# A decoder layer on one core: the first batch's small steps on VectorE, the first half of the query heads turned by DMA in batches 2 and 3, and all orders written anew

## The chip, the cores and the metric

The kernel runs on one core of one Trainium2 chip. Its time is the device time of a whole execution in microseconds (us). In three runs the kernel before took 338.31, 338.74 and 339.48 us; the median is 338.74 us. A separate execution was profiled: it took 339.31 us, of which the span from the first to the last instruction is 336.6 us.

The engines are called as in the profile: PE (TensorE), DVE (VectorE), ACT (ScalarE), POOL (GpSimd) and SP (SyncE, which here only issues DMAs).

## The reference

One decoder layer over 4 batches of 256 tokens with 256 channels, in float32. Three blocks stand behind each other, each on a layer norm of the running x and each added to x:

```python
x = x + attn(layernorm(x), w_attn, w_proj, norm_w)        # 16 query heads, 4 key/value heads, width 16, rotary, causal, rms norm of the output
x = x + xattn(layernorm(x), ctx_2048, ...)                # 16 heads over 256 context tokens, q and k with rms norm over all 256 channels
x = x + ffn(layernorm(x), ...)                            # 8 experts of 176, top 2 of a softmax, and a shared part of 352
```

Of the cross attention only the image half has keys, since the context has 256 tokens and the cut between image and text lies at 257. The feed-forward block computes all experts for all tokens: `silu(x @ gate) * (x @ up)`, times the token's weight for the expert (0 where it isn't among its two), times the down weights.

## The kernel before, in words

**Tiles.** Tokens lie on 128 partitions in two tiles (`TT = 2`) or, turned, in the free dimension. A float32 product is made of three products of a high and a low part (`product`, L1058 to L1066): high x high, high x low, low x high. Weights arrive by DMA in 20 pieces in a double buffer `stage`; ACT rounds the high part and POOL subtracts it to get the low part (`weight`, L575 and L715). Queries and keys of a head are stored as six blocks of 16 bfloat16 columns (three parts each of 8 bits, placed so that one product gives all cross terms): ACT writes the high blocks (`q_hi`), POOL or DVE subtracts (`q_rest`, L503), ACT writes the middle blocks (`q_mid`), and POOL or DVE writes the rest (`q_low`, L511).

**Turning the heads.** The stack of 16 heads, tokens on partitions, has to be turned so that the 96 columns lie on partitions (`QT`). For a group of 4 heads PE makes 8 transposes (`self_T`, `x_T`, `unstack`, L1105 to L1122) and DVE or ACT copies the bank (L494). Where SP has a step `self_D` or `x_D`, a DMA transpose of 8 heads and one token tile takes their place (`turn`, L554 to L564): number 0 is the first token tile of heads 0 to 7, 1 that of heads 8 to 15, 2 and 3 the second token tile of each. The kernel before does numbers 1 and 3 in batches 1 to 3, so the second half of the heads; the first half is turned on PE. The keys of the cross attention (`ctx_D`) are all turned by DMA.

**Attention.** For each head PE makes the scores once for the row maximum (`self_m`, `x_m`; DVE reduces them, L904 and L906). POOL cuts the maxima in three parts (L767), PE turns them (`self_nm`, `x_nm`), DVE copies, and a DMA puts them under the queries in `QT` (L541). Then the scores are made again with the maximum subtracted (`self_s`, `x_s`), ACT takes the exponential into one of 5 buffers (L654), PE multiplies four heads by the values (`self_v`, `x_v`), DVE copies (L500), PE turns back (`self_o`, `x_o`), DVE divides, PE turns again (`self_y`, `x_y`), and the projection follows.

**Feed-forward.** 14 chunks of 128 rows (the last has 96). For chunk n: `F` on PE (12 matmuls), tanh on ACT (L676), two passes on DVE (`Fa` L1027, `Fb` L1032), for expert chunks the token weight on POOL (`M`, L765), the high part on ACT (`A`, L690), the low part on POOL (`A`, L759), and the down product `D` on PE (L1281). A chunk that belongs to the shared part has no `M`.

**The order.** Nothing is scheduled at run time. The table `PLAN` (L42 to L149) lists for each engine its steps with their batch behind the dot, and each engine does them in that order, waiting on semaphores. Batches overlap by it: self attention of batches 1 and 2 stands among the cross attention of batch 0. `BANKS` gives each result on PE one of seven PSUM banks. `warm` steps on PE are fillers: matmuls of 512 columns whose result nobody reads (L1284 to L1292), as many as `WARM` says at each place.

## Time and profile before

| | |
|---|---|
| median of 3 runs | 338.74 us |
| profiled execution | 339.31 us |
| its span | 336.6 us |
| PE busy | 317.5 us (94%) |
| DVE, ACT, POOL busy | 241.8, 193.2, 187.2 us |
| chain that ended last, by engine | PE 66%, DVE 16%, POOL 8%, issue 5% |

A busy PE is the time in which the profile sees a matmul in work; the 77 recorded fillers count as busy too. The chain that ended last is followed back from the last instruction, at each step to what released it. The tenths say how full each fortieth of the span is, so a PE digit below 9 is a place where PE waited; they don't say whether the matmuls there were fillers.

### The profile page before, as it was taken

The numbers are of one execution on the slowest core, as the hardware profiler recorded it, in microseconds if no ns is written. First come the engines' busy times: TensorE is split into PE (matmuls) and PEld (weight loads), VectorE is DVE, ScalarE is ACT, GpSimd is POOL, SyncE is SP. The second block draws the span as 40 slices with busy tenths as digits, with TensorE's granted clock in tenths as the row PEclk, the third lists the DMA queues.
The fourth block names the chain that finished last, engine by engine and source line by source line (L and its number), as shares of the span: only waits on it lengthen the run. The fifth ranks groups of instructions, "written<-read, shape, count | busy, mean of one in ns | idle before, by whom it ended". The sixth has DMA issues, their size and how long they took to land.

```text
span 336.6 us, 8098 instructions
## 1 busy us (share of the span) xinstructions
PE 317.5 (94%) x2945; PEld 264.0 (78%) x2946; DVE 241.8 (72%) x645; ACT 193.2 (57%) x434; POOL 187.2 (56%) x328
## 2 busy tenths in 40 slices
PE   6999789897999999899999999999999999999993
PEld 2578557564567788577988999789998889999993
DVE  5489499569949979995977899845996737455431
ACT  2554973787594497376558754675337644453441
POOL 5776789939657534304635684443245326554663
PEclk9999999999899999999999999999999999999999
DMA  7423268245331404005410201112200000000000
GB/s 259 143 64 100 75 175 187 80 121 144 95 83 46 94 35 64 2 5 64 95 35 2 64 2 35 36 31 64 62 4 4 33 2 0 2 2 32 3 0 31
DMA packets 40587, 19.99 MB, mean 59 GB/s; under 512 B 33004, under 2 KB 38860, under 8 KB 40548
## 3 DMA queue, kind: packets, MB, share of 16 engines
q1 hardware_dynamic: 39072, 17.35, 20.7%
q10 hardware_dynamic: 1476, 2.14, 1.8%
q8 instruction: 23, 0.38, 0.5%
q14 instruction: 16, 0.13, 0.1%
HBM read 10.37 MB, written 1.05 MB: 34 GB/s over the span
## 4 chain that ended last, share of the span: by engine, by line
PE 66%; DVE 16%; POOL 8%; issue 5%; ACT 3%; DMA 2%; POOLq 0%; DVEq 0%; ACTq 0%
PE bank L1063 27%; PE bank L1281 10%; PE bank L1205 7%; DVE mx L904 5%; PE bank L1145 3%; DVE mx L906 3%; PE bank L1086 2%; PE bank L1120 2%; PE bank L1182 2%; PE bank L1183 2%; DVE xn L829 2%; PE bank L1176 2%; PE bank L1268 2%; PE bank L1292 1%; PE bank L1178 1%
## 5 line engine op out<-in xcount | busy, mean ns | idle before, releaser
L654 ACT ACTIVATE prob<-bank 128x384 f32<-128x384 f32 (+1 forms) x128 | 62.0, 552 | 20.1 <-PE bank L1183 9.8
L759 POOL TENSOR_TENSOR act_l<-stage,act_h 128x256 fp32r<-128x256 f32 (+1 forms) x56 | 41.1, 738 | 36.1 <-ACT act_h L690 36.1
L765 POOL TENSOR_TENSOR stage<-stage 128x256 f32<-128x256 f32 x44 | 32.5, 739 | 25.4 <-DVE stage L1032 19.6
L1027 DVE SCALAR_TENSOR_TENSOR stage<-stage,bank 128x256 f32<-128x256 f32 (+1 forms) x56 | 23.2, 416 | 30.0 <-ACT stage L676 29.5
L906 DVE TENSOR_REDUCE mx<-bank 128x2 f32<-128x512 f32 x64 | 40.7, 679 | 1.2 <-PE bank L1145 1.2
L690 ACT CAST act_h<-stage 128x256 fp32r<-128x256 f32 (+1 forms) x56 | 22.6, 407 | 28.0 <-POOL stage L765 13.3
L676 ACT ACTIVATE stage<-bank 128x256 f32<-128x256 f32 (+1 forms) x56 | 21.5, 387 | 28.8 <-PE bank L1063 14.5
L1281 PE MATMUL bank<-wd_h,act_h 128*128 128x256 f32 (+1 forms) x112 | 33.9, 303 | 1.8 <-POOL act_l L759 1.8
L904 DVE TENSOR_REDUCE mx<-bank 128x3 f32<-128x384 f32 x64 | 31.9, 550 | 4.6 <-PE bank L1135 4.5
L1063 PE MATMUL bank<-fT_h,wg_h 128*128 128x256 f32 (+1 forms) x112 | 33.9, 303 | 0.2 <-DVE mx L906 0.2
L1281 PE MATMUL bank<-wd_l,act_h 128*128 128x256 f32 (+1 forms) x112 | 31.6, 282 | 0.0
L1281 PE MATMUL bank<-wd_h,act_l 128*128 128x256 f32 (+1 forms) x112 | 31.5, 282 | 0.0
L1063 PE MATMUL bank<-fT_l,wg_h 128*128 128x256 f32 (+1 forms) x112 | 31.4, 280 | 0.0
L1063 PE MATMUL bank<-fT_h,wg_l 128*128 128x256 f32 (+1 forms) x112 | 31.4, 280 | 0.0
L1063 PE MATMUL bank<-fT_h,wu_l 128*128 128x256 f32 (+1 forms) x112 | 31.3, 280 | 0.0
L1063 PE MATMUL bank<-fT_h,wu_h 128*128 128x256 f32 (+1 forms) x112 | 31.3, 279 | 0.0
L1063 PE MATMUL bank<-fT_l,wu_h 128*128 128x256 f32 (+1 forms) x112 | 31.2, 279 | 0.0
L1281 PEld LDWEIGHTS bank<-wd_h,act_h 128*128 128x128 f32 (+1 forms) x112 | 21.1, 189 | 3.6 <-ACT act_h L690 2.5
L1032 DVE SCALAR_TENSOR_TENSOR stage<-stage,bank 128x256 f32<-128x256 f32 (+1 forms) x56 | 23.0, 414 | 1.1
L500 DVE COPY oT<-bank 128x256 f32<-128x256 f32 x32 | 13.4, 419 | 13.4 <-PE bank L1205 12.9
L1063 PEld LDWEIGHTS bank<-fT_h,wg_h 128*128 128x128 f32 (+1 forms) x112 | 20.9, 187 | 1.3 <-issue 0.6
L1145 PE MATMUL bank<-KT_x,QT 96*128 96x256 bf16 x128 | 20.3, 280 | 1.3 <-DVE mx L906 1.0
(190 smaller groups left out, 986.4 us busy)
## 6 DMA issues: line engine op xcount, KB each, us to landing
stage<-in_wg SPq DMA_DIRECT2D x4, 442.0 KB, 4.2
stage<-in_wu SPq DMA_DIRECT2D x4, 440.0 KB, 3.4
stage<-in_wd SPq DMA_DIRECT2D x4, 384.0 KB, 3.1
x_res<-in_x SPq DMA_DIRECT2D x4, 256.0 KB, 7.7
rot<-in_ctxT ACTq DMA_DIRECT2D x4, 256.0 KB, 2.7
out<-x_res SPq DMA_DIRECT2D x4, 256.0 KB, 2.2
rows<-in_rows ACTq DMA_DIRECT2D x1, 896.0 KB, 7.0
stage<-in_w_attn SPq DMA_DIRECT2D x1, 384.0 KB, 3.7
```

The source lines that it names most:

```text
L654: A.activation(prob[:, prob_turn[kind + "_s", b, h], 0:width], banks[kind + "_s", b, h][:, 0:width], ACT.Exp, scale=HD ** -0.5)\
L690: A.copy(act_p[0][0:r, m % 2], act[0:r, m % 2]).then_inc(ah_ready.sem, 1)
L759: L.tensor_tensor(act_p[1][0:r, m % 2], act[0:r, m % 2], act_p[0][0:r, m % 2], ALU.subtract).then_inc(al_ready.sem, 1)
L765: L.tensor_tensor(act[:, n % 2], act[:, n % 2], cb[:, c // 2 % 2, c % 2 * S:(c % 2 + 1) * S], ALU.mult).then_inc(fc_ready.sem, 1)
L904: ins = V.tensor_reduce(mx[:, :, h], ps[:, 0:3 * P].rearrange("p (b k) -> p b k", k=P), AX.X, ALU.max)
L906: ins = V.tensor_reduce(mx[:, 0:TT, h], two(ps[:]), AX.X, ALU.max)
L1027: V.scalar_tensor_tensor(part, part, 1.0, g, ALU.add, ALU.mult).then_inc(fa_ready.sem, 1)
L1032: V.scalar_tensor_tensor(part, part, 0.5, u, ALU.mult, ALU.mult).then_inc(fb_ready.sem, 1)
L1063: ins = e.matmul(out, lhs[i][:, c, lcols], rhs[j][:, c, rcols], start=n == 0, stop=n == len(todo) - 1, skip_group_check=True)
L1145: ins = e.matmul(banks["x_m", b, h][:, t * S:(t + 1) * S], QT[0:SW, h, tile(t)], KT_x[0:SW, h, :], start=True, stop=True, skip_group_check ...
L1205: ins = e.matmul(o, v, p, start=kt == 0, stop=kt == TT - 1, skip_group_check=True, tile_position=(0, VW * j))
L1281: ins = e.matmul(two(Y[:])[:, t], act_p[ai][0:r, m % 2, tile(t)], wd[wi][0:r, c, :], start=m == 0 and t == 0 and i == 0, stop=m == NCH - 1 ...
```

## The change

1. **First batch.** Four kinds of small steps go from POOL to DVE for batch 0: the low part of the first weight piece (`W0.0`), the sum of the rotary parts (`rot`), `q_rest` and `q_low` of both token tiles. The same for the low part of the last two chunks of the last batch (`A12.3`, `A13.3`).
2. **Turning.** SP gets `self_D` and `x_D` numbers 0 and 2 in batches 2 and 3. Eight groups on PE (`self_T0`, `self_T1`, `x_T0`, `x_T1` of batches 2 and 3; 64 transposes) and their eight copies (4 on DVE, 4 on ACT) go.
3. **Chunks.** The second chunk of the shared part is now the last of each batch. An expert chunk was last before.
4. **Weights and context.** The pieces of the context's keys and values are loaded ahead of those of the projection and the cross queries. The context of batch 0 lands in `oT` and no longer waits for the rotation.
5. **Ends.** The last addition and the store are made by token tile; the other batches' too. ACT makes a copy of one element ahead of its first DMA issue.
6. **Orders.** `PLAN`, `BANKS` and `WARM` are new. There are 16 places with 99 fillers where there were 6 with 78.

```diff
     "tensor": """
-        warm0.0 ln0_T.0 warm1.0 qkv0.0 qkv1.0 warm2.0 self_T0.0 self_Tk.0 self_T1.0 ...
+        warm0.0 ln0_T.0 warm1.0 qkv0.0 qkv1.0 warm2.0 self_Tk.0 self_T0.0 self_T1.0 ...
...
-WARM = (12, 8, 23, 12, 15, 8,)
+WARM = (12, 9, 18, 3, 7, 3, 2, 3, 6, 15, 4, 2, 8, 3, 2, 2,)
...
-CHUNKS = [NCH - 1] + list(range(NEC, NCH - 1)) + list(range(NEC))
+CHUNKS = [NCH - 1] + list(range(NEC, NCH - 2)) + list(range(NEC)) + [NCH - 2]
...
+        def context_of(b):
+            return ctxT if b else oT[:, 0:KC]
...
         def values_out(kind, copy, e):
             def step(b, g):
                 e.wait_ge(*banks.ready(kind + "_v", b, g))
+                if (kind, b, g) == ("self", 0, 0):
+                    e.wait_ge(*cl_ready(b, 1))
...
             def store(b):
-                sp.wait_ge(*x3_ready(b, 1))
-                sp.dma_start(out_v[b], x[:, b]).then_inc(out_done.sem, 16)
+                for t in range(TT):
+                    sp.wait_ge(*x3_ready(b, t + 1))
+                    sp.dma_start(out_v[b][:, t], x[:, b, t]).then_inc(out_done.sem, 16)
...
+            e.wait_ge(warm_ready, 1)
+            A.copy(small[:, 7:8], prob[:, 0, 0:1])
             program("scalar", {
...
-                "W": weight, "ctx": context_low, "qkv": rotated, ...
+                "W": weight_low(e, L), "ctx": context_low, "qkv": rotated(e, L), ...
...
-                "qkv": qkv, "ctx_k": ctx_keys, ...
+                "qkv": qkv, "W": weight_low(e, V), "rot": rotated(e, V), "A": act_low(e, V), "ctx_k": ctx_keys, ...
```

`weight_low`, `rotated` and `act_low` are the three functions that POOL had, now taking the engine, with a wait that keeps their counts in order across the two engines.

**The first batch.** POOL before, from the low part of the first weight piece on; `rot` is the rotated queries and keys, `stack` the blocks of the queries, `stack_k` those of the keys:

```order
L719 TENSOR_TENSOR wqkv_l<-stage,wqkv_h 128x2x192 x2
L719 TENSOR_TENSOR wp_l<-stage,wp_h 128x2x128 x2
L724 TENSOR_TENSOR rot<-rot 128x320 x2
L508 TENSOR_TENSOR rot<-rot,stack 128x256
L508 TENSOR_TENSOR rot<-rot,stack_k 128x64
L508 TENSOR_TENSOR rot<-rot,stack 128x256
L508 TENSOR_TENSOR rot<-rot,stack_k 128x64
L516 TENSOR_TENSOR stack<-rot,stack 128x16x16 x2
L516 TENSOR_TENSOR stack_k<-rot,stack_k 128x4x16 x2
```

DVE now, from the second token tile's rotary products to the copies of the turned heads:

```order
L872 TENSOR_TENSOR rot<-bank,rope_c 128x320
L874 TENSOR_TENSOR rot<-bank,rope_s 128x160 x2
L877 COPY V_s<-bank 128x4x16
L541 TENSOR_TENSOR rot<-rot 128x320
L515 TENSOR_TENSOR rot<-rot,stack 128x256
L1061 MEMSET V_x 128x32
L1063 TENSOR_TENSOR rows<-rows 128x256
L515 TENSOR_TENSOR rot<-rot,stack 128x256
L523 TENSOR_TENSOR stack<-rot,stack 128x16x16 x2
L915 COPY KT_s<-bank 96x1024
L499 COPY QT<-bank 96x1024 x2
```

The rotation's sum and the query passes moved to DVE; the key passes (`stack_k`) stayed on POOL. The keys are now turned and copied ahead of the queries.

**The cross attention of batch 0 on PE.** L1120 turns heads, L1205 is `x_v`, L1133 to L1135 are the maxima's products of batch 2. Before, from the end of the projection of batch 1 on:

```order
L1063 MATMUL bank<-wp_h,xT_l 128x256
L1120 MATMUL bank<-identb,stack 96x128 x8
L1205 MATMUL bank<-prob,V_x 17x256 x8
L1133 MATMUL bank<-mask_q,identb 128x2x128
L1134 MATMUL bank<-KT_s,QT 128x128
L1135 MATMUL bank<-KT_s,QT 128x256
L1182 MATMUL bank<-QT,KT_x 128x256
```

Now, from the last scores (L1205 of the new file) on; L1227 is `x_v`, L1314 the filler:

```order
L1205 MATMUL bank<-QT,KT_x 128x256
L1314 MATMUL bank<-identb 128x512 x2
L1227 MATMUL bank<-prob,V_x 17x256 x8
L1314 MATMUL bank<-identb 128x512 x8
L1227 MATMUL bank<-prob,V_x 17x256 x8
L1155 MATMUL bank<-mask_q,identb 128x2x128
L1156 MATMUL bank<-KT_s,QT 128x128
L1157 MATMUL bank<-KT_s,QT 128x256
L1108 MATMUL bank<-ident,xn 128x128 x4
```

The maxima of batch 2 began among the scores of batch 0; they now begin behind the last `x_v`, and fillers stand between the steps of `x_v`.

**SP's queue there.** Before, from the second placing of cross maxima of batch 0 on (L541 places maxima, L536 loads weights, L563 turns):

```order
L541 DMA QT<-mT 3x8x256
L536 DMA stage<-in_wd 128x256
L563 DMA_TRANSPOSE QT<-stack 128x8x128 x2
L536 DMA stage<-in_wd 96x256
L541 DMA QT<-mT 3x8x256
L563 DMA_TRANSPOSE KT_x<-stack 128x8x128 x4
```

Now (L574, L569 and L597 are the same three):

```order
L574 DMA QT<-mT 3x8x256
L597 DMA_TRANSPOSE QT<-stack 128x8x128
L569 DMA stage<-in_wd 128x256
L597 DMA_TRANSPOSE QT<-stack 128x8x128 x3
L569 DMA stage<-in_wd 96x256
L597 DMA_TRANSPOSE KT_x<-stack 128x8x128 x4
L574 DMA QT<-mT 3x8x256 x2
```

Two transposes of the queries of batch 2 became four (numbers 0, 1, 2, 3), and the placing of batch 2's first maxima stands behind the four of the context.

## Rows read from the trace of the kernel before

**Rows 1.** The page, parts 1 and 2: busy time, then busy tenths of PE by slice.
```profile
PE 317.5 (94%) x2945; PEld 264.0 (78%) x2946; DVE 241.8 (72%) x645; ACT 193.2 (57%) x434; POOL 187.2 (56%) x328
...
PE   6999789897999999899999999999999999999993
```

**Rows 2.** Windows: us, busy time (instructions) of PE, PEld, DVE, ACT, POOL; clock; DMA.
```profile
160.00:180.00 20.00, 20.00 (x212) 17.69 (x211) 15.67 (x44) 12.01 (x30) 9.72 (x18) 1.00 0.24 55
...
320.00:337.00 17.00, 11.46 (x94) 10.90 (x92) 4.90 (x11) 5.01 (x13) 8.36 (x12) 0.99 0.04 15
```

**Rows 3.** Timeline: start, length, engine, line, operation; fillers, then a group of turned heads.
```profile
11.93 5.14 PE L1292 MATMUL bank<-prob 128*128 128x512 bf16 x22
...
185.96 1.05 PE L1120 MATMUL bank<-identb,stack 128*96 128x128 bf16 x16
186.83 0.36 PE L1281 MATMUL bank<-wd_h,act_h 128*128 128x256 f32 x1
```

**Rows 4.** Timeline of the first batch, PE, DVE and POOL, 6 to 20.2 us.
```profile
6.08 1.48 DVE L829 TENSOR_SCALAR xn<-x_res,mv,rstd 128x256 f32<-128x256 f32 x2 [1.19 <-POOL rstd L735]
...
11.16 0.49 DVE L851 TENSOR_TENSOR rot<-bank,rope_c 128x320 f32<-128x320 f32 x1 [1.54 <-PE bank L1063]
...
12.16 0.48 DVE L851 TENSOR_TENSOR rot<-bank,rope_c 128x320 f32<-128x320 f32 x1
12.19 2.11 POOL L724 TENSOR_TENSOR rot<-rot 128x320 f32<-128x320 f32 x2 [0.44 <-DVE rot L853]
...
16.14 1.30 POOL L516 TENSOR_TENSOR stack<-rot,stack 128x256 bf16<-128x256 f32 x2
...
17.49 0.65 PE L1120 MATMUL bank<-identb,stack 128*96 128x128 bf16 x8 [0.42 <-POOL stack L516]
...
19.84 0.27 PE L1133 MATMUL bank<-mask_q,identb 128*128 128x256 bf16 x1
...
20.12 0.27 PE L1133 MATMUL bank<-mask_q,identb 128*128 128x256 bf16 x1
```

**Rows 5.** Two lines of DVE: lengths in ns, min/median/max.
```profile
L829 DVE TENSOR_SCALAR xn<-x_res,mv,rstd x24: 399/408/1206, 6.1 to 285.5; 128x256 f32<-128x256 f32 x24
...
L508 DVE TENSOR_TENSOR kr<-kr,stack x8: 412/420/1012, 72.4 to 233.6; 128x256 f32<-128x256 f32 x8
```

**Rows 6.** The line of the DMA transposes: issue in ns, then landing.
```profile
L563 SPq DMA_TRANSPOSE QT<-stack x14: 1232/1286/2472, 39.9 to 236.0; - x14
...
DMA to landing us min/median/max: 2.7/2.8/4.6
```

**Rows 7.** Timeline of ACT, 90 to 98 us, and of PE at 100.89 us.
```profile
90.29 0.62 ACT L662 CAST xT_h<-bank 128x512 fp32r<-128x512 f32 x1
...
94.17 0.41 ACT L646 ACTIVATE rows<-bank 128x256 bf16<-128x256 f32 x1
...
94.90 1.02 ACT L494 COPY QT<-bank 96x1024 bf16<-96x1024 bf16 x1
95.79 2.56 ACT L654 ACTIVATE prob<-bank 128x512 f32<-128x512 f32 x5
...
100.89 1.06 PE L1205 MATMUL bank<-prob,V_x 128*17 128x256 f32 x16
```

**Rows 8.** Fillers at 85 us (timeline), and the windows there.
```profile
85.03 3.08 PE L1292 MATMUL bank<-identb 128*128 128x512 bf16 x8
...
85.20:87.90 2.70, 2.70 (x9) 0.96 (x7) 2.70 (x5) 0.13 (x1) 2.70 (x3) 0.59 0.02 5
```

**Rows 9.** Timeline of the last two chunks.
```profile
327.87 0.28 PE L1063 MATMUL bank<-fT_h,wu_l 128*128 128x256 f32 x1
...
330.15 0.73 POOL L765 TENSOR_TENSOR stage<-stage 128x256 f32<-128x256 f32 x1
...
331.40 0.72 POOL L759 TENSOR_TENSOR act_l<-stage,act_h 128x256 fp32r<-128x256 f32 x1 [0.52 <-ACT act_h L690]
...
332.26 0.36 PE L1281 MATMUL bank<-wd_h,act_h 128*128 128x256 f32 x1 [0.99 <-POOL act_l L759]
```

More of the change, by code:

```diff
@@ new lines @@
+        self_s15.0 self_Tk.1 self_v3.0 self_m0.1 self_m1.1 self_m2.1 self_m3.1 self_m4.1 self_o0.0 self_o1.0 self_m5.1 self_m6.1 self_m7.1 self_m8.1
+        self_m9.1 self_m10.1 self_y.0 ctx_k.1 self_m11.1 self_m12.1 self_m13.1 self_m14.1 self_nm0.1 self_proj.0 self_m15.1 warm5.0 ln0_T.2 warm6.0
+        self_s0.1 self_s1.1 self_s2.1 qkv0.2 qkv1.2 self_s3.1 self_nm1.1 self_s4.1 self_s5.1 self_v0.1 self_s6.1 self_s7.1 ln1_T.0 self_s8.1 self_s9.1
+        self_s10.1 self_s11.1 self_v1.1 xq.0 self_s12.1 self_s13.1 self_v2.1 self_s14.1 self_s15.1 warm7.0 self_v3.1 self_Tk.2 self_o0.1 self_o1.1
@@ new lines @@
+        warm8.0 self_y.1 x_T0.0 x_T1.0 x_m0.0 x_m1.0 x_m2.0 self_proj.1 x_m3.0 x_m4.0 x_m5.0 x_m6.0 x_m7.0 x_m8.0 x_m9.0 x_m10.0 x_m11.0 x_m12.0
+        x_m13.0 x_m14.0 x_nm0.0 x_m15.0 warm9.0 x_s0.0 x_s1.0 x_s2.0 x_s3.0 x_s4.0 x_s5.0 x_nm1.0 x_s6.0 x_s7.0 x_v0.0 warm10.0 x_s8.0 x_s9.0 x_s10.0
+        x_s11.0 x_s12.0 x_v1.0 x_s13.0 x_s14.0 x_s15.0 warm11.0 x_v2.0 warm12.0 x_v3.0 self_m0.2 ln0_T.3 self_m1.2 x_o0.0 x_o1.0 self_m2.2 self_m3.2
+        self_m4.2 qkv0.3 qkv1.3 self_m5.2 x_y.0 self_m6.2 ctx_v.1 self_m7.2 self_m8.2 x_proj.0 self_m9.2 ctx_k.2 self_m10.2 self_nm0.2 self_m11.2
@@ L1035, in ffn_add @@
                 e.wait_ge(*down_done(b, NCH))
-                V.tensor_tensor(x[:, b], two(Y[:]), x[:, b], ALU.add).then_inc(x3_ready.sem, 1)
+                for t in range(TT):
+                    V.tensor_tensor(x[:, b, t], two(Y[:])[:, t], x[:, b, t], ALU.add).then_inc(x3_ready.sem, 1)
             def cross_constants(b):
```

259 lines of the change are left out of this document (131 added, 128 removed).

## The prediction, made before the changed kernel was run

> **What bounds the kernel now.** I read the page's busy times first, then PE's tenths, then windows, then the timeline at the few places where PE isn't full. PE is busy for 317.5 of 336.6 us, and from the eighteenth slice on (143 us) every digit is 9 but the last, which is 3 [rows 1]. A window there is full to the end: 20.00 of 20 us, while DVE has 15.67 and ACT 12.01 us [rows 2]. So from about 145 us until the tail the kernel is as long as the matmuls that are left, and a step taken off PE there is worth its whole length. Ahead of that PE has digits of 6 to 9, and of what counts as busy some is filler: 22 recorded fillers lie in the 5.14 us from 11.93 us on, one each 0.22 us when the modelled length of the last is left out [rows 3]. Of the 78 fillers 12 run before the first useful matmul. In this first part the chain through DVE, ACT and POOL decides, and PE gains nothing from having less to do. The tail is the third part: 11.46 busy us in the last 17 [rows 2].
>
> The sum is made against the profiled execution, 339.31 us with a span of 336.6 us (2.7 us lie around it); the median of the runs is 338.74 us, 0.57 less. I take the same difference off the median.
>
> **The change, part by part.**
>
> *Turned heads.* A group of 8 transposes takes (186.83 - 185.96) / 2 = 0.44 us of PE [rows 3]. Eight groups go: 3.5 us. Two of them (self attention of batch 2) stood among the scores of batch 0's cross attention, where PE wasn't the limit, and I count them at nothing there. The other six stand in the full part: 6 x 0.44 = -2.6 us. What hid the copies of a group was other PE work; they free DVE and ACT and nothing waits for that. What comes instead is late: two DMA issues of 1.29 us and a landing of 2.8 us [rows 6], 5.4 us from the low parts of the queries to a turned half. In the new order other batches' work must cover this. For the cross queries of batches 2 and 3 and the self queries of batch 3 many steps of `PLAN` stand between `q_low` or `xq_low` and the first maximum (for the self queries of batch 3 the start of batch 0's feed-forward block and the cross attention of batch 1), so I count no wait. The cost without that cover is a rival below.
>
> *Self queries of batch 2, the one place without slack.* SP does `self_D1.2` ahead of `self_D2.2`, and 1 waits for the last scores of batch 0 since it overwrites their half of `QT`. So the first half too is whole only two issues and a landing after them. That is why no maximum of batch 2 can fill the scores of batch 0 any more: eight of them (`self_m0` to `self_m7`) stood ahead of the end of the last `x_v` of batch 0, and now none does. The other useful steps of PE ahead of that point are the same but for the two turned groups. Call it point M: 100.89 us plus about 1.0 us, so 101.9 us before [rows 7]. A maximum takes 0.28 us of PE (19.84 to 20.12 us) [rows 4]: 8 x 0.28 = +2.2 us come behind M.
>
> *ACT ahead of M.* Between the first exponential of batch 0's cross attention and M, ACT had work from 90.29 us on without a pause: exponentials at 2.56 / 5 = 0.51 us each, and among them a cast of 0.62 us for batch 1's `self_y`, its square sums (94.17 to 94.90, 0.73 us) and the copy of a turned group (94.90 to 95.79, 0.89 us) [rows 7]. The first two are now done ahead of the exponentials, where ACT was idle waiting for scores, the third is gone. That gives 0.62 + 0.73 + 0.89 = 2.2 us; I take -2.1. The stage lasted from the end of the fillers at 88.1 us [rows 8] to 100.89, 12.8 us, and would last 10.7. PE has in it 16 pairs of score products (512 columns in all, so 0.22 each like a filler), three `x_v` of 1.0 and 14 fillers: 3.5 + 3.0 + 3.1 = 9.6 us, which ACT still covers. Bounds: nothing, if PE's new steps ahead of the scores (`self_o`, `self_y` and the projection of batch 1) push the scores back by as much; and -2.1 more, if the opposite holds. The rotary products of batch 2 cost DVE 1.0 us for each token tile (11.16 to 12.16) [rows 4], 2.0 us in all, and stood ahead of batch 1's last maxima; they now stand behind them.
>
> *First batch.* POOL's pair of low passes for the queries took 1.30 us (16.14 to 17.44), and the first turned head followed at 17.49 us [rows 4]. DVE does one such pass in 0.42 us [rows 5], 0.84 the pair: -0.46 us. The two sums of the rotation were 2.11 us on POOL, but ACT's casts pace what follows them, so I count nothing more. The normalisation took 1.48 us there [rows 4] where two take 2 x 0.41 [rows 5]; POOL's first weight pass ran beside it, which is now DVE's own and comes after it. That would give 0.66 us more, of which 9 fillers instead of 8 behind the first transposes give 0.2 back and the rest waits for ACT. Together -0.5 us, between 0 and -1.3.
>
> A row speaks against this part: the line of DVE's subtractions has a median of 420 ns and a longest of 1012 ns [rows 5], so such a pass is sometimes held for more than its own length. The key passes stay on POOL and now run beside the query passes on DVE. The Trainium skill (SBUF — State Buffer, section SBUF: two separate sides) says that DVE and POOL share a pair of ports under an exclusive lock, and that a DVE instruction with two inputs in SBUF can be blocked for a whole POOL instruction that reads SBUF. By that rule the first batch's gain would be 0, by the rows' medians 0.5; the slow normalisation beside a POOL pass [rows 4] agrees with it.
>
> *Tail.* The last product of `F` begins at 327.87 us and the last `D` at 332.26: PE has only three other `D` (some 2.1 us) in between, and the last waits for POOL, which does the token weight (0.73) and the low part (0.72) of each of the last chunks in turn [rows 9]. Now the last chunk has no token weight, and the low parts of the last two are DVE's at about 0.42. The chain of the last chunk (tanh, two passes on DVE, cast, low part) gets shorter than the `D` ahead of it plus a little: 0.73 for the token weight, 0.30 for each low part, and what queued on POOL: -1.7 us. Bounds -1.0 (only the token weight and one low part) and -2.1 (no wait left). The store in two halves: the last half still leaves after the same addition; nothing, at most 0.3 either way.
>
> *Fillers.* 21 more than before. Ahead of M there are 92 and 78, behind M 7 where there were none. A filler costs nothing where PE would have waited. Between M and 143 us PE still has a digit of 8 [rows 1], so I count the 7 (1.5 us) as hidden; if that cover is gone they cost +1.5. Weights of the context ahead of the projection's, and the context in `oT`: their consumers come later than both; nothing.
>
> *Sum.* First batch -0.5, ACT ahead of M -2.1, maxima behind M +2.2, turned heads -2.6, tail -1.7: **-4.7 us**. From 339.31 that is 334.6, from the median **334.0 us**. Its own range is 331.5 to 336.
>
> **The rivals.**
>
> *Fillers at half rate.* Ahead of the first cross scores stand 15 fillers where there were 8. The 8 ran from 85.03 to about 87.95 us, 0.36 us each, at a granted clock of 0.59 in the window, so mostly at the lower level, 1.2 GHz [rows 8]. PE had waited for maxima just before. If the clock falls there again, 15 take 5.5 us instead of 3.3: +2.2, 336.2 us. For it: PE's maxima stage is as thin as before. Against it: the projection of batch 1 now stands in it.
>
> *More than the sum.* If batch 1's self attention really comes 2 us earlier by the moved rotary products, and that carries through to the cross scores of batch 0: -2.1 more, 331.9 us. For it: these products were on DVE in front of the maxima. Against: they now stand in front of batch 0's own normalisation.
>
> *No change: the full part loses its packing.* Before, no PE time was lost there. The new order puts longer runs of scores side by side. A run of 8 with 5 buffers makes PE wait for three exponentials at 0.51 less its own 0.22: 0.9 us. Five such runs cost 4.4 us and end at 338.4 us.
>
> *Slower: the DMA turn bare.* A turned half comes 5.4 us after its low parts, where PE and a copy took 0.87 + 1.0; it is 3.5 us later. There are four places (self and cross, batches 2 and 3). If the turn is bare at one, the gain shrinks to 1.2; from two on it is lost: -4.7 + 7.0 = +2.3, 341.0 us. For it: the queue of SP is in order, so a turn stands behind others that wait for scores of another batch, and the longest issue took 2.47 us [rows 6]. Against: three of the four places have many steps between.
>
> **How the numbers follow.** The forecast 0.48, fillers at half rate 0.14, more than the sum 0.16, packing lost 0.10, slower 0.12. A difference under 0.3% (1.0 us) can't be told from none here. Faster than 337.7 us are the first three, 0.78. Packing lost is mostly no change: 0.09 with the edges. Slower by over 0.3%: 0.13. The range that leaves out 2 in 10 goes from 330.5, just under the second gain, to 338.8, just over the lost packing.
>
> **What would show it.** In the changed profile: the first maximum's product at about 19.4 us instead of 19.84; the end of the last `x_v` of batch 0 near 99.3 instead of 101.9; no idle time of PE in front of a self or cross maximum of batches 2 and 3 with a DMA as its releaser; PE full from about 145 us on; the last `D` some 2.5 us after the last `F` instead of 4.4. The prediction is wrong if M isn't earlier, if PE waits for `QT` from a DMA transpose, or if windows between 145 and 320 us show less than 19.8 of 20 us busy.

## The result: slower by 1.3%, and the profile after

The changed kernel takes 343.66 us (median of 4, 342.75 to 344.46) against 339.11 us for the kernel before in the same session: a ratio of 1.0126, 95% interval 1.0072 to 1.0179. The forecast of 334.0 us and its range are both missed, on the other side. The profiled execution took 344.37 us with a span of 342.6 us.

The page first: busy time, then the busy tenths of PE.

```profile
PE 323.1 (94%) x2903; PEld 263.9 (77%) x2903; DVE 243.9 (71%) x655; ACT 190.9 (56%) x431; POOL 181.5 (53%) x318
...
PE   8999998888999899899999999999999999969995
```

Against [rows 1] PE is 5.6 us busier although 3.5 us of transposes are gone: 21 more fillers and work at a lower clock count as busy. And the row of 9s that ran unbroken from the eighteenth slice has a 6 at its end, in slice 36 (300 to 308 us). Windows of the kernel after (columns as in [rows 2]):

```profile
90.00:100.00 10.00, 9.53 (x98) 4.17 (x98) 1.97 (x6) 7.99 (x16) 4.78 (x6) 1.00 0.67 116
110.00:120.00 10.00, 8.40 (x65) 5.68 (x64) 9.92 (x31) 4.02 (x10) 6.49 (x16) 1.00 0.30 67
144.00:146.00 2.00, 2.00 (x18) 0.96 (x20) 1.58 (x9) 1.41 (x4) 0.17 (x1) 0.50 0.00 0
160.00:180.00 20.00, 20.00 (x187) 18.76 (x185) 16.49 (x45) 10.23 (x22) 14.18 (x24) 1.00 0.24 54
300.00:320.00 20.00, 17.33 (x137) 16.93 (x136) 11.84 (x42) 8.40 (x22) 10.43 (x15) 0.91 0.04 15
306.00:308.00 2.00, 0.00 (x0) 0.00 (x0) 1.85 (x6) 1.15 (x3) 1.36 (x2) 0.87 0.00 0
308.00:310.00 2.00, 2.00 (x10) 2.00 (x11) 1.64 (x5) 0.09 (x1) 0.00 (x0) 0.50 0.04 8
```

The same two early stretches of the kernel before:

```profile
90.00:100.00 10.00, 9.76 (x111) 6.40 (x109) 4.45 (x11) 9.29 (x20) 4.48 (x9) 1.00 0.32 84
110.00:120.00 10.00, 9.40 (x97) 7.63 (x99) 9.49 (x31) 5.64 (x14) 6.19 (x14) 1.00 0.33 73
```

The middle is as full as before (20.00 of 20). DVE is nearly idle ahead of M (1.97 of 10 us, before 4.45) and has no pause behind it (9.92 of 10). And PE does nothing at all from 306 to 308 us, then works at the lower clock (0.50, 1.2 GHz). It does so from 144 to 146 us, too, where the kernel before has 1.00. What PE waited for in the kernel after, in total, times, longest:

```profile
PE bank L1280 <- DVE cp L1034: 2.7, 1, 2.7
PE bank L1108 <- DVE xn L850: 2.2, 3, 1.3
PE bank L1167 <- DVE mx L927: 1.1, 5, 0.3
PE bank L1155 <- DMA QT<-stack: 0.8, 1, 0.8
```

To place the loss I set the matmuls of both traces against the steps of `PLAN`, one by one. The *own time* of a step is what its matmuls take at the full clock when nothing holds them; *lost* is the time that passes minus the own time of the steps done, fillers counted as lost. All steps together: own time 284.5 us before and 281.0 after, so the eight groups did go (-3.5); lost 48.7 and 58.5. By stretches, from one starting step to the next:

```
stretch                                   before   after   difference (of it lost)   predicted
start to x_v3.0 (M begins)                 100.9    98.8      -2.1 (+1.1)              -2.6
x_v3.0 to x_s5.1                            43.1    45.5      +2.4 (+2.8)              +2.2
x_s5.1 to F0.3                             152.4   153.2      +0.8 (+3.0)              -2.6
F0.3 to F13.3                               30.2    36.7      +6.5 (+4.3)               0
F13.3 to D13.3                               5.7     4.3      -1.4 (-1.3)              -1.7
```

(In the fourth row 2.2 us is work that the new order does later, and that is missing from the rows above it; that is why the lost time is the column to read.) Three of the five came within 0.5 us. The two stretches which I called full, with nothing to lose, lost 7.3 us together.

### The profile page after: what moved, and what is told of

Its sections match the earlier page's. It is cut to its first block, busy times and chain, and to the rows that moved or that the text cites. A ratio compares the mean times of both kernels' runs of the same rounds, so it can differ in the third digit from the quotient of the medians.

```text
span 342.6 us, 8094 instructions
## 1 busy us (share of the span) xinstructions
PE 323.1 (94%) x2903; PEld 263.9 (77%) x2903; DVE 243.9 (71%) x655; ACT 190.9 (56%) x431; POOL 181.5 (53%) x318
## 4 chain that ended last, share of the span: by engine, by line
PE 61%; DVE 21%; ACT 7%; issue 4%; POOL 3%; DMA 2%; SPq 0%; DVEq 0%; ACTq 0%; POOLq 0%
PE bank L1085 26%; PE bank L1303 10%; PE bank L1227 7%; DVE mx L927 5%; DVE mx L925 4%; ACT prob L689 3%; PE bank L1314 2%; PE bank L1204 2%; PE bank L1108 2%; PE bank L1167 2%; PE bank L1205 2%; DMA stage<-in_w_attn 2%; PE bank L1290 1%; PE bank L1239 1%; PE bank L1198 1%
## 5 line engine op out<-in xcount | busy, mean ns | idle before, releaser
L689 ACT ACTIVATE prob<-bank 128x384 f32<-128x384 f32 (+1 forms) x128 | 61.0, 548 | 21.0 <-PE bank L1227 8.6
L550 POOL TENSOR_TENSOR act_l<-stage,act_h 128x256 fp32r<-128x256 f32 (+1 forms) x54 | 39.9, 738 | 35.4 <-ACT act_h L725 33.4
L927 DVE TENSOR_REDUCE mx<-bank 128x2 f32<-128x512 f32 x64 | 39.6, 676 | 0.2 <-PE bank L1167 0.2
L1303 PE MATMUL bank<-wd_h,act_h 128*128 128x256 f32 (+1 forms) x112 | 34.8, 311 | 0.6 <-ACT act_h L725 0.5
L1085 PE MATMUL bank<-fT_h,wg_h 128*128 128x256 f32 (+1 forms) x112 | 34.1, 304 | 0.5 <-issue 0.2
L1085 PE MATMUL bank<-fT_l,wg_h 128*128 128x256 f32 (+1 forms) x112 | 31.4, 280 | 0.0
L1085 PE MATMUL bank<-fT_h,wg_l 128*128 128x256 f32 (+1 forms) x112 | 31.4, 280 | 0.0
L1085 PE MATMUL bank<-fT_h,wu_l 128*128 128x256 f32 (+1 forms) x112 | 31.3, 280 | 0.0
L1085 PE MATMUL bank<-fT_h,wu_h 128*128 128x256 f32 (+1 forms) x112 | 31.3, 279 | 0.0
L1085 PE MATMUL bank<-fT_l,wu_h 128*128 128x256 f32 (+1 forms) x112 | 31.2, 278 | 0.0
L1085 PEld LDWEIGHTS bank<-fT_h,wg_h 128*128 128x128 f32 (+1 forms) x112 | 20.9, 187 | 2.7 <-issue 1.6
L1303 PEld LDWEIGHTS bank<-wd_l,act_h 128*128 128x128 f32 (+1 forms) x112 | 21.7, 194 | 0.0
```

Of the source, the lines that this page charges most:

```text
L550: engine.tensor_tensor(act_p[1][0:r, m % 2], act[0:r, m % 2], act_p[0][0:r, m % 2], ALU.subtract).then_inc(al_ready.sem, 1)
L689: A.activation(prob[:, prob_turn[kind + "_s", b, h], 0:width], banks[kind + "_s", b, h][:, 0:width], ACT.Exp, scale=HD ** -0.5)\
L927: ins = V.tensor_reduce(mx[:, 0:TT, h], two(ps[:]), AX.X, ALU.max)
L1085: ins = e.matmul(out, lhs[i][:, c, lcols], rhs[j][:, c, rcols], start=n == 0, stop=n == len(todo) - 1, skip_group_check=True)
L1303: ins = e.matmul(two(Y[:])[:, t], act_p[ai][0:r, m % 2, tile(t)], wd[wi][0:r, c, :], start=m == 0 and t == 0 and i == 0, stop=m == NCH - 1 ...
```

## The experiments

All medians below are beside runs of the kernel before on the same chip (339.05 to 339.51 us). The ratio to those is formed from the runs and can differ from the quotient of the two medians by 0.2%. The kernel after itself was timed only beside its own runs of the kernel before (4 runs, an interval of 0.5% or 1.8 us to either side), so a difference of a median from its 343.66 us is that uncertain. M is again the last `x_v` of batch 0 (`x_v3.0`).

### The parts that might pay by themselves

The code of the change with the order of before (`b_code`); with it, the first batch's steps on VectorE (`b_head`); or the last two remainders on VectorE (`b_tail`).

```diff
 b_head, vector:  ln0n.0 +W0.0 ln0_T.0 +ln0s.1 qkv0.0 +rot0.0 qkv1.0 +rot1.0 +q_rest0.0 const.0 +q_rest1.0 +q_low0.0 +q_low1.0
 b_head, gpsimd:  -W0.0 -q_rest0.0 -q_rest1.0 -q_low0.0 -q_low1.0 -qkv0.0 -qkv1.0
 b_tail, vector:  ... Fb13.3 +A12.3 +A13.3 y_out.3        gpsimd:  -A12.3 -A13.3
```

> The kernel before with only the small code changes that move no step between engines: the context of batch 0 in oT, the last addition and the stores by token tile, and ACT's one-element copy ahead of its DMA issues. Orders, chunks and weight pieces are those of before. Theory A (the loss of the changed kernel lies in its new order): 339 us, within 1 us of before. Rival B (the parts themselves lose): above 340 us. It is also what the next two runs are compared with.

> The same as b_code, and the first batch's small steps on DVE (the low part of the first weight piece, the sums of the rotation, the low passes of the queries), with 20 fillers instead of 23 ahead of the first turned heads; all else in the order of before. Theory A: the first product for maxima starts 0.5 to 1 us earlier than at 19.84 us, and the time is 0.3 to 1 us below b_code. Rival B (DVE and POOL hold each other up): it doesn't start earlier, and the time is the same or above.

> The same as b_code, and the low parts of the last two chunks of the last batch on DVE instead of POOL; chunk order of before. Theory A: the last down product starts about 3.6 us after the last gate-up product instead of 4.4, and the time is 0.6 to 1 us below b_code. Rival B: DVE is held up by POOL and nothing is gained.

Measured: `b_code` 338.54 (0.9992, 0.9961 to 1.0023), `b_head` 338.10 (0.9989, 0.9956 to 1.0023), `b_tail` 338.15 (0.9971, 0.9942 to 1.0001). None of them harms. In `b_tail` the last `D` begins 5.0 us behind the last `F`, before 5.7; the token weight of the last chunk, which the new list of chunks also removes, was not part of it. Both ends together:

> The kernel before with the three parts that did not harm singly: the code of the change (the first context in oT, stores by token tile, the early copy on ScalarE), the first batch's small steps on VectorE, and the last two remainders on VectorE. If the gains at the two ends add up (they lie 300 us apart, with a stretch between in which TensorE has no wait): -0.5 at the start and -0.7 to -1.0 at the end, 337.6 to 338.2 against a kernel before of 339.1 to 339.5, a ratio of 0.996. Rival (the ends are within what one execution differs from another): a ratio of 0.999 to 1.001.

338.51 against 339.40: 0.9976, 0.9951 to 1.0000. The gain of the ends is real at best by a hair. So the loss comes from the rest of the change: the orders with their fillers, the turned heads, the list of chunks and the order of the weight pieces. The last two were not tried by themselves.

### Turned cross queries in the order of before

```diff
 b_turnx, tensor:  -x_T0.2 -x_T1.2 -x_T0.3 -x_T1.3
 b_turnx, sync:    +x_D0.2 +x_D2.2 x_D1.2 x_D3.2   (and the same in batch 3)
```

> The kernel before, with the first half of the cross queries of batches 2 and 3 turned by DMA (four groups of transposes and four copies go, four DMA transposes come), all else in the order of before but the first maximum's product of batch 2, which stands behind one more gate-up product. Theory A (in the full part each group is worth its 0.44 us of PE): 1.8 us faster, 337.3 us. Rival B (the DMA turn comes late and PE waits for it): 0 to 3.5 us slower, with a wait for a DMA of QT in front of the maxima's products.

Measured 339.45, a ratio of 1.0014 (0.9986 to 1.0041). Four groups, 1.76 us of PE's work in its full stretch, are gone and on the whole nothing is gained. Waits of PE for GpSimd's remainders, the kernel before and then this one:

```profile
PE bank L1281 <- POOL act_l L759: 1.8, 2, 1.0
```

```profile
PE bank L1281 <- POOL act_l L759: 2.4, 4, 1.0
```

Two waits have become four. From `x_proj.1` to `x_proj.2` the lost time grows by 3.0 us here and by 1.1 in the kernel before: `D7.0` and `D8.0` now wait for chunks that ScalarE and GpSimd haven't finished. I read this as the cover of these chunks gone with the transposes: batch 0's feed-forward block and PE were both tight at once, and a window at 20.00 of 20 doesn't show the second. That is a reading: the waits above grow by 0.6 us only, and `F10.0` also moved ahead of the first maximum. No wait for the transfer itself shows.

But the two places differ. From `x_proj.1` to `x_proj.2`, where batch 2's two groups stood, this kernel takes 69.0 us and the kernel before 68.1: the two groups gave nothing and 0.9 us came on top (0.3 to 1.0 against the seven other traces in this order). From `x_proj.2` to `F0.3`, where batch 3's stood, it takes 59.7 us against 60.6: here they were worth their whole 0.9 us, as predicted. The seven others have 60.6 or 60.7 us there.

### Turned self queries of batch 2

```diff
 b_turnself2, tensor:  -self_T0.2 -self_T1.2 ; self_m0.2 self_m1.2 behind x_v2.0
 b_turnself2, sync:    x_nm1.0 W18.0 +self_D0.2 +self_D2.2 self_D1.2 self_D3.2
 b_selfearly, sync:    x_nm1.0 +self_D0.2 +self_D2.2 W18.0 self_D1.2 self_D3.2
```

> The kernel before, with one edit: in batch 2 alone the first half of the self-attention query heads is turned by DMA, and not by TensorE; their first two maxima stand behind the second values step of the cross attention. My theory (the transfer itself is harmless, what costs is what was moved with it): two groups of transposes of 0.44 us go from a stretch in which TensorE has work all the time, so M, the start of the last values step of batch 0's cross attention, comes 0.5 to 0.9 us earlier than 100.9, no wait of TensorE for the transfer shows, and the whole is 338.3 (337.6 to 339.0). Rival (the transfer comes late or takes bandwidth from the weights that stream in at that time): a wait of TensorE or VectorE of 1 us or more ahead of the first maximum of batch 2, M not earlier, 339.5 to 341. Second rival (as with the cross queries): the transposes were a cover, TensorE waits elsewhere for the same 0.9 us: 339.1, M at 100.9.

> The kernel before, with the same turn of batch 2's first half of self queries by DMA as in b_turnself2, but with both DMA turns of that half ahead of the load of weight piece 18 in SP's row, and not behind it. Theory (in b_turnself2 the transposes were issued only at 97.1, behind that load, at 1.3 us each, and landed at about 101.3; TensorE waited 2.6 us for them and then ran at half rate for 3.4 us): issued at about 90 to 92 they land by 96, the wait goes, and with it the half-rate stretch: 338.3 to 339.8. Rival (the queue is not it, the transposes of TensorE were the cover of ScalarE's exponentials): M at 103 or later, 342 or more.

`b_turnself2`: 344.13, a ratio of 1.0152 (1.0084 to 1.0220), slower than any expectation. Two groups less on PE cost 4.6 us. SP's row, and PE's first maximum of batch 2:

```profile
96.65 0.35 SPq L536 DMA_DIRECT2D stage<-in_wd  x1
97.11 5.31 SPq L563 DMA_TRANSPOSE QT<-stack  x4
...
101.48 0.27 PE L1133 MATMUL bank<-mask_q,identb 128*128 128x256 bf16 x1 [2.58 <-DMA QT<-stack]
```

The four transposes are issued from 97.11 us on, 1.3 us each, behind a weight load that stands ahead of them in the row. The second starts at 98.4, and PE goes on at 101.48 after a wait of 2.58 us for it: 2.9 us (the median landing here) count from the start of its issue. The clock of the window 100 to 110 us is 0.83. In `b_selfearly`:

```profile
93.40 0.72 SPq L541 DMA_DIRECT2D QT<-mT  x1
94.23 2.62 SPq L563 DMA_TRANSPOSE QT<-stack  x2
97.04 0.44 SPq L536 DMA_DIRECT2D stage<-in_wd  x1
```

341.01, a ratio of 1.0054 (1.0024 to 1.0083), between the two expectations. The half is issued 2.9 us earlier, whole at about 95.5 + 2.9 = 98.4, and of the 4.6 us 3.1 are gone with the wait and the lower clock. How much exactly is open: the intervals of the two kernels all but touch, and in the traces `x_v3.0` starts 17.1 us behind `x_s0.0` in `b_turnself2` and 15.4 us here, 1.7 less. The rest stays. Even now the issue stands behind the placing of batch 0's maxima (93.40), too late for `self_m0.2` and `self_m1.2` to run among the scores as before. All eight maxima follow each other behind `x_v2.0`, at 0.5 us each on DVE, and the 15.4 us stand against 12.9 in the kernel before. In this order the turn by DMA of this half is a loss.

### Are batch 2's maxima behind M the loss?

That was my first reading: eight maxima, 0.5 us each on DVE, had left the idle stretch ahead of M for the full one behind it. Two kernels put some or all of them back, in the place of fillers (14 and 10 less, all ahead of M).

```diff
 a_self2, tensor:  x_s3.0 +self_T0.2 x_s4.0 ... x_v0.0 +self_T1.2 x_s8.0 ... x_v1.0 +self_m0.2 ... x_s15.0 +self_m1.2 x_v2.0 +self_m2.2 ... +self_m7.2 x_v3.0
 a_self2, sync:    -self_D0.2 -self_D2.2
 a_early, sync:    x_nm1.0 self_D0.2 +self_D2.2 W18.0 self_D1.2 -self_D2.2 self_D3.2
 a_early, tensor:  x_s15.0 +self_m0.2 +self_m1.2 x_v2.0 +self_m2.2 +self_m3.2 x_v3.0      (fillers 11 and 12: -10)
```

> The kernel after, with the first half of batch 2's self-attention query heads turned by TensorE again, as in the kernel before, and their eight maxima back in the cross attention of batch 0 (ahead of M); the three filler places of that stretch are empty, and the banks from there to batch 2's values steps are dealt out anew. My theory (the maxima behind M are the loss, as VectorE was idle for half of 80 to 100 us and has no pause from 100 to 120 us): two groups of transposes cost 0.9 us of TensorE at most, mostly beside ScalarE's exponentials, the stretch from M to the sixth exponential of batch 1's cross attention shortens by 2 to 3 us from 45.5: in sum 341.0 to 342.5, against 343.66. Rival (TensorE's own work is the bound there and the new order elsewhere has the loss): M comes 0.9 later, nothing comes back behind it, 344 to 345.

> The kernel after, with the second of the two DMA turns of batch 2's first half (self_D2.2) issued behind the first one, at about 92, and not behind that of the second half, at 96.8; and with four of batch 2's maxima in the place of ten fillers, ahead of the last two values steps of batch 0's cross attention; banks dealt out anew from there. Theory (the turn by DMA cost what it did because the transfer came so late that the maxima had to go behind M): the four maxima find their rows, M moves by no more than 0.5 us, VectorE has 2 us less behind M, and the kernel comes to 341.5 to 343. Rival (behind M the maxima were themselves the cover for the chain from the values to the next norm, as putting all eight ahead of M with TensorE's transposes gave nothing back): 343.7 to 345.

345.72 (1.0175, 1.0118 to 1.0231) and 344.29 (1.0136, 1.0102 to 1.0170; its profiled execution was its fastest, 342.2). The stretch from `x_v3.0` to `x_s5.1` takes 46.0 and 45.7 us, in the kernel after 45.5: with eight or four maxima less in it, it isn't shorter, at the full clock but for the last 0.7 us in the kernel after. The lost time in it grows instead (11.3 and 9.9 us, against 8.6): where they had stood, the maxima covered other waits. The theory falls.

### Fillers

> The kernel after, without its fillers from the fourth place on (60 multiplications of zeros at 13 places); the first three places stay. My theory: they stand in waits of TensorE that are there anyway, or keep the clock from falling, so taking them away gains at most 0.5 us, and may cost a half-rate stretch of 3.4 us more (1.7 us): 343.0 to 345.5. Rival (the fillers are a price of their own, as 15 of them took 4.45 us at the half clock ahead of the cross attention's first exponentials, and others stand in stretches with work ready): the first 2 to 4 us of the difference come back, 339.5 to 341.5.

349.08, a ratio of 1.0272 (1.0215 to 1.0330): without the 60 fillers the kernel is 5.4 us slower still. Windows of this kernel:

```profile
80.00:100.00 20.00, 11.97 (x101) 5.71 (x100) 11.20 (x21) 13.53 (x25) 13.68 (x23) 0.83 0.37 69
120.00:140.00 20.00, 19.12 (x194) 14.59 (x193) 15.01 (x41) 13.70 (x34) 5.08 (x12) 0.86 0.11 26
```

The clock is 0.83 and 0.86 there (after: 0.91 and 1.00). M starts at 100.0 instead of 98.8, and `x_s5.1` at 150.7 instead of 144.3, so most of the loss comes behind M, where only 7 fillers stood. Taken together they are not a price, and neither expectation holds: the kernel needs them far more than I thought. The Trainium skill (TensorE: Matmul & The Clock Gate, section HAM oscillation — how this bites in real kernels) says that a TensorE which waits between bursts falls back to the lower clock and pays for it in the work that follows. The trace agrees in kind, by the 0.83 and the 0.86; how much of the 5.4 us is the clock and how much the order that was made with the fillers in it, these runs don't separate.

### What holds the second norm of batch 1

The step times of both kernels side by side gave the clue: M begins 2.1 us earlier in the kernel after, but `ln1_T.1`, the transposes of batch 1's second norm, starts at 115.7 us in both, and `x_s5.1` at 144.0 us before and 144.3 after. DVE (then GpSimd and PE) of the kernel after on the way there:

```profile
94.32 0.42 DVE L507 COPY oT<-bank 128x256 f32<-128x256 f32 x1 [2.62 <-PE bank L1227]
97.13 0.42 DVE L507 COPY oT<-bank 128x256 f32<-128x256 f32 x1 [2.39 <-PE bank L1227]
...
102.99 1.01 DVE L925 TENSOR_REDUCE mx<-bank 128x3 f32<-128x384 f32 x2
...
106.89 0.87 DVE L970 SCALAR_TENSOR_TENSOR kr<-bank,rrms,rows 128x256 f32<-128x256 f32 x2
...
109.21 0.68 DVE L976 TENSOR_TENSOR x_res<-kr,x_res 128x512 f32<-128x512 f32 x1
...
104.24 1.44 POOL L523 TENSOR_TENSOR stack<-kr,stack 128x256 bf16<-128x256 f32 x2
...
77.26 0.28 PE L1085 MATMUL bank<-wp_h,xT_l 128*128 128x256 f32 x1
...
115.69 0.66 PE L1108 MATMUL bank<-ident,xn 128*128 128x128 f32 x4 [0.22 <-DVE xn L850]
```

The product of batch 1's projection is there at 77.5 us (L1085 with `wp`). DVE takes it up at 106.89 (L970), because in its row it stands behind sixteen steps (from `x_v2.0` to `x_y.0`) and its buffer `kr` is read by GpSimd for the context keys until 105.68. Ahead of M DVE is idle for 2.62 and 2.39 us at a time; behind it the maxima (two in 1.01 us at 102.99) stand in the same row. Moving that chain:

```diff
 vector:  x_v1.0 +self_proj.1 +self_add.1 +ln1s.1 x_v2.0 ... x_y.0 -self_proj.1 +ln1n.1 ...
 gpsimd:  W17.0 +ln1s.1 W18.0 ...
-    kr[:, t]                                   # rows of self_proj
+    (rot if b == 1 else kr)[:, t]              # with a wait for batch 2's low parts of q and k
-WARM places 13, 14 = 3, 2
+WARM places 13, 14 = 0, 0                      # not in b_own
```

> The kernel after, with batch 1's projection norm, addition and sums for the next norm (self_proj.1, self_add.1, ln1s.1 on VectorE, 2.8 us; ln1s.1 on GpSimd) put ahead of M, behind the second values step, where VectorE is busy 1.97 of 10 us; for that, batch 1's projected rows go to rot and not to kr, which is still read for the context keys until 105.7. ln1n.1 stands right behind x_y.0, and the fillers of places 13 and 14 (5) are left out. Theory (this chain on VectorE holds ln1_T.1 at 115.7, and with it all that follows up to batch 1's exponentials): ln1_T.1 starts at 112.5 to 113.5, x_s5.1 at 141.5 to 142.5, the kernel comes to 341 to 342, against 343.66 for after. Rival (TensorE's own row or the maxima set the pace, the chain has slack): ln1_T.1 moves by the fillers left out and no more, 1.1 us, and what follows stands where it stood: 343 to 344.

Measured 340.38, a ratio of 1.0032 (1.0005 to 1.0059), 3.3 us less than the kernel after:

```profile
94.22 0.87 DVE L977 SCALAR_TENSOR_TENSOR rot<-bank,rrms,rows 128x256 f32<-128x256 f32 x2
95.12 0.89 DVE L983 TENSOR_TENSOR x_res<-rot,x_res 128x512 f32<-128x512 f32 x1
...
113.16 0.63 PE L1115 MATMUL bank<-ident,xn 128*128 128x128 f32 x4
```

`ln1_T.1` starts at 113.2 and `x_s5.1` at 141.4, near what this theory said. Of the 2.5 us at `ln1_T.1` 1.1 are the fillers left out, but these alone would give nothing: in `a_nofill`, without them and with the chain where it was, the steps at their two places (`self_m12.2` to `self_m13.2`, `self_m14.2` to `ln1_T.1`) take 1.3 and 1.1 us as in the kernel after, now as waits. Not all of the 3.3 us is the chain, though. The profiled execution of `a_own` has the full clock from 80 to 148 us, where the kernel after falls to the lower one twice. In the order of before:

> The kernel of b_headtail (the order of before, with the first batch's small steps and the last two remainders on VectorE), with batch 1's projection norm, addition and sums for the next norm ahead of M in the same way, behind the second values step. In this order VectorE is busy 4.5 us from 90 to 100 and 19.5 from 100 to 120, while TensorE waits for little there (the time it has lost grows by 2 us from 104 to 130, against 5 in the kernel after). Theory: 0.5 to 1 us of these waits goes, 337.3 to 338.0 against 338.5. Rival (TensorE's own work is the bound here in the order of before): 338.3 to 338.7. Against both: the chain ahead of M delays the values and with them M by 1 us, 339 to 339.5.

Measured 343.15 (1.0141, 1.0101 to 1.0181), the worst of what was expected and more: PE waits once for 4.0 us.

```profile
PE bank L1211 <- DVE mx L925: 4.0, 1, 4.0
```

There the moved steps stand ahead of batch 2's first maximum, which this order has ahead of M, and `x_v2.0` starts 15.6 us behind `x_s0.0` instead of 10.1. So the chain has room ahead of M only where the maxima aren't. It was not tried whether another buffer than `rot` would mend that.

### The last batch's router

In the kernel after PE waits at this line, just before the stretch at the lower clock:

```profile
308.00 0.43 PE L1280 MATMUL bank<-identb,cp 128*72 128x128 bf16 x2 [2.67 <-DVE cp L1034]
```

From the logits (`gl.3`, 300.4) to the gates (`cpt.3`, 308.0) the chain on DVE takes 7.6 us, 7.5 before. In the old order seven steps of PE's work stood between them, 7.1 us; in the new one `F1.3 D9.2 F2.3 D10.2`, 4.3 us.

```diff
 a_cpt, tensor:  D10.2 -cpt.3 D11.2 D12.2 +cpt.3 cb0.3 F3.3
 a_cptfill, router_out, b == 3:  wait_free; +12 matmuls of identb (128x512) into the bank of cpt.3; wait for cp_ready
```

> The kernel after, with one step moved on TensorE: the transpose of the last batch's gates (cpt.3) behind two more down steps (D11.2, D12.2). My theory of the last part (the chain of the router on VectorE, 7.6 us from its logits on, has only 4.3 us of TensorE's work beside it in the new order, TensorE waits 2.7 us, and the clock falls to half for 3.4 us behind it): the wait shrinks by the two steps, 1.2 us, to about 1.5; if the clock then stays up, a further 1.7 us comes back. So 341 to 342.5, against 343.66. Rival (VectorE is the bound there, since chunks 0 and 1 of the last batch and the gates go through the same engine): the wait only moves to the next step that needs VectorE, 343.3 to 344.

> The kernel after, with 12 multiplications of nothing (128x512) put into the wait of TensorE for the last batch's gates, in the bank that the transpose then overwrites; no step is moved. The wait of 2.7 us stays, as it is the chain on VectorE. If the half-rate stretch of 3.4 us behind it is worth what its steps took over (2.8 + 0.7 + 0.6 us, of which 2.7 are the wait, so about 1.7), the kernel comes to 341.7 to 342.3, with the clock at full rate from 300 to 320. Rival (the moved step of a_cpt gained its 2.0 us by closing the wait, and the clock hardly matters): 343.4 to 344.

`a_cpt` 341.65 (1.0059, 1.0024 to 1.0094), 2.0 us less than after. What PE waits for there now, and the window of `a_cptfill`:

```profile
PE bank L1303 <- POOL act_l L550: 1.4, 1, 1.4
```

```profile
300.00:320.00 20.00, 19.93 (x158) 17.99 (x157) 12.65 (x44) 9.05 (x24) 11.11 (x16) 1.00 0.04 15
```

`a_cptfill` 342.79 (1.0088, 1.0058 to 1.0119). With the fillers in the wait the clock stays at 1.00, and from `F0.3` to `F13.3` its trace has 35.5 us against 36.7; by the timed runs it is 0.9 us, and the intervals of the two kernels overlap. In `a_own` the same wait comes at the full clock without fillers in it, and the stretch takes 35.5 us, too. So the lower clock behind the wait costs about 1.2 us where it comes, and it doesn't always come; what it is worth in the median isn't settled. It is also the larger part of what `a_cpt` gained in its trace, 35.0 against 36.7 us: at the full clock the moved step is worth 0.5 us (35.5 to 35.0), as 1.4 of the 2.7 us come back as the wait for GpSimd above. Both mended:

> As a_own, with the gates' transpose of the last batch (cpt.3) two down steps later, as in a_cpt, which alone gave 2.0 us. The two places are 190 us apart with full stretches of TensorE between. Theory: both gains hold, 339 to 340, level with the kernel before. Rival (the first gain is lost in the stretches between, as the feed-forward chains there need their cover): 341 to 341.7, as a_cpt alone.

338.72, a ratio of 1.0002 (0.9978 to 1.0026): the loss of the change is gone. The two edits gave 3.3 and 2.0 us alone and 4.9 together by the medians, 0.94%, 0.67% and 1.24% by the ratios. A last step to fill the wait for GpSimd:

```diff
 a_best, tensor:  D10.2 +F3.3 D11.2 D12.2 cpt.3 cb0.3 -F3.3 F4.3
```

> As a_own_cpt, with F3.3 on TensorE behind D10.2 of batch 2 (two down steps and the gates' transpose earlier than before), banks dealt out anew from there. Theory (what TensorE lacks there is a step of its own while GpSimd makes the remainder of chunk 11): the wait of 1.4 us goes, 337.2 to 338.0, the first version in this order ahead of the kernel before. Rival (the chunks' chain on VectorE, ScalarE and GpSimd is the bound from F0.3 on; what is done early on TensorE is waited for later, at D13.2 or D0.3): 338.5 to 339.

339.73 (1.0018, 0.9997 to 1.0039): the rival. The wait at chunk 11 goes, but `F0.3` to `F13.3` takes 35.7 us against 35.0: PE waits later, 1.7 us in two waits for ScalarE. With the three rows of PE that were tried from `F0.3` on, the wait for the chunks' chain on DVE, ScalarE and GpSimd only changes its place. No version is beyond doubt faster than the kernel before; the best are `b_tail` and `b_headtail`.

## Why the prediction was wrong

**First batch, -0.5: right in size, thin in reason.** The first maximum's product starts at 18.82 instead of 19.84 us, 1.0 earlier. Part of it may not be the steps on DVE: in nine profiles with the new order of SP's row, which loads the identity ahead of the first weights, it starts at 18.4 to 19.2; in nine with the old row between 19.0 and 21.9. DVE's passes of the kernel after:

```profile
13.84 0.53 DVE L515 TENSOR_TENSOR rot<-rot,stack 128x256 f32<-128x256 f32 x1
...
15.07 0.42 DVE L515 TENSOR_TENSOR rot<-rot,stack 128x256 f32<-128x256 f32 x1 [0.36 <-ACT stack L661]
...
15.99 0.95 DVE L523 TENSOR_TENSOR stack<-rot,stack 128x256 bf16<-128x256 f32 x2 [0.49 <-ACT stack L669]
```

The low pair takes 0.95 us where GpSimd took 1.30 [rows 4] and medians gave 0.84; of the two passes ahead of it, the first runs beside one of GpSimd's (0.36 us, from 13.72 on) and takes 0.53, the second starts when GpSimd's next (0.49 us, from 14.38 on) is over and takes 0.42. The rule of the Trainium skill which I weighed (SBUF — State Buffer, section SBUF: two separate sides) lets a DVE instruction with two inputs in SBUF be blocked while a GpSimd instruction that reads SBUF has the shared ports. There is one such case in these rows: 0.24 us of the GpSimd pass were left when DVE's began, and DVE's is 0.11 us longer. The trace agrees with a hold, but not with one for all that was left.

**ACT ahead of M, -2.1: near in size.** From the first exponential's product (`x_s0.0`) to `x_v3.0` it is 11.2 us against 12.9, -1.7; M begins at 98.8 and ends at 99.8, said 99.3. That ACT's moved steps are the reason was not tested by itself.

**Maxima behind M, +2.2: size right by luck, reason wrong.** The stretch behind M grew by 2.4 us. I priced eight maxima on PE, but the own time of the stretch didn't grow, as other steps left it; the lost time did, by 2.8 us, 1.5 of them the 7 new fillers. `a_self2` and `a_early` show that they weren't it, `a_own` that in this order it was the projection's chain on DVE, which stands behind them in the row and in `kr`. I had looked at what was moved, not at what the moved steps were put in front of. Together the three terms came to +0.3 where I had -0.4: the stretch ahead of M gave 2.1 us, and none of it got through to batch 1.

**Turned heads, -2.6: this step failed.** Own time fell by 3.5 us as counted, but the lost time between `x_s5.1` and `F0.3` grew by 3.0. I took a window of 20.00 of 20 as proof that PE alone sets the pace. `b_turnx` says no: without four groups the same end. In batch 3's place two groups were worth what I counted, in batch 2's they gave nothing and 0.9 us came on top, by my reading because the feed-forward chain had just as little room. In the kernel after about 1.4 of the 3.0 us (1.9 against 0.5) lie before `x_proj.1`. Of these 0.9 are the lower clock: it is 0.50 from 144 to 146 us, and `x_v0.1` takes 1.91 us there instead of about 1.0; `a_own`, `a_self2` and `a_early` have the full clock at this step and are 0.9 us shorter. Why it falls in some traces isn't shown, as PE is as idle ahead of it in `a_early` (busy 1.20 of the 2 us from 140 to 142, in the kernel after 1.25) and keeps the full clock. Of the rest 1.2 us lie behind `x_proj.2`, in the cross attention of batch 3, in small waits which I can't put down to single causes. For the self queries of batch 2 I had seen that SP's row makes the half late, and drew from it only that the maxima go behind M. The rival of the bare DMA turn had the mechanism: `b_turnself2` is that case. In the kernel after the wait itself is 0.8 us, once. It wasn't the cause of the result, though its time, 341.0, was nearest to it; that is luck.

**Nothing for the last batch: this step is missing from the sum.** The full part was one number for 180 us. I didn't ask for each chain of the feed-forward block how much of PE's work stands beside it in the new row. It could have been counted: 7.5 us of chain, 7.1 us of cover before and 4.3 after. The lost time of this stretch grew most of all, by 4.3 us: 2.7 are the wait for the router and about 1.2 the lower clock behind it. Moving the step in `a_cpt` makes the stretch 1.7 us shorter, but 1.2 of them are the clock; the chunks' own chain takes back most of the wait, in `a_own_cpt` and in `a_best`, too.

**Tail, -1.7: it was -1.4.** The last `D` begins 338.55 - 335.53 = 3.0 us behind the last product of `F`, before 4.4 [rows 9]; said 2.5. The two remainders on DVE aren't 2 x 0.42, one each as it comes; they run as a pair behind the last pass, in 0.99 us:

```profile
336.71 0.42 DVE L1053 SCALAR_TENSOR_TENSOR stage<-stage,bank 128x256 f32<-128x256 f32 x1
337.19 0.99 DVE L550 TENSOR_TENSOR act_l<-stage,act_h 128x256 fp32r<-128x256 f32 x2
...
335.53 0.28 PE L1085 MATMUL bank<-fT_h,wu_l 128*128 128x256 f32 x1
337.77 0.36 PE L1303 MATMUL bank<-wd_h,act_h 128*128 128x256 f32 x1 [0.54 <-ACT act_h L725]
338.55 0.28 PE L1303 MATMUL bank<-wd_h,act_h 128*128 128x256 f32 x1
```

**Fillers, nothing: right for the wrong reason.** As a whole they cost nothing because without them the kernel is slower. The rival of fillers at half rate did happen (15 in 4.45 us, from 83.15 on), and `x_s0.0` follows right behind them. In `a_own` and `a_early` the clock is full there and it comes 3.5 us after the first filler, so the half rate cost 0.9 us, and not the 2.2 of the rival.

## What to carry to other kernels

An engine that is busy to 100% in every window isn't always the only bound: take work off it, and chains that it covered may come out (in one of two places here). Before counting such a saving, take each chain with a fixed length (a router, a norm, a transfer) and sum the work of the full engine that the new order leaves beside it. And when steps are moved behind a point, look at what stands behind them in the same engine's row and shares their buffers; the steps themselves may be harmless.

## What the runs showed of the hardware

- The start of a program varies by itself: with the old load order the first maximum came between 19.0 and 21.9 us, and in one of these traces (`b_selfearly`) PE waited 1.5 us for the load of the identity.
- A DMA transpose of half the heads of one token tile takes 1.3 us of SP's row and lands 2.8 us later, counted from the start of its issue (at worst 4.9 in the kernel after). A half of two tiles is so whole 4.1 us after the first issue, not 5.4 as I had it; what made it late was the place in SP's row: one weight load ahead of it cost 3.1 us by the medians and 1.7 us in the traces.
- A wait of 2.7 us on PE was followed by work at the lower clock (0.50 in the window 308 to 310 us). With 12 matmuls of nothing in the same wait it was 1.00, but in `a_own` it stayed there without them, too. The same kernel can so differ by 1.2 us at one such place.
